# Moving the side rows' normalisation to ScalarE and staggering the side work of a fused transformer front

### Which function is being tuned?

```python
x = x + 0.5 * _L0_ffn_ref(_layernorm(x))      # 16 experts, top 2 by sigmoid scores, one shared expert
x = x + _L0_attn_ref(_layernorm(x))           # silu(q), silu(k), rotated; qk then v; layernorm; * u; @ Wout
x = x + 0.5 * _L0_ffn_ref(_layernorm(x))
x = x + 0.5 * _L1_ffn_ref(_layernorm(x))      # relu(x @ w1 + b1) @ w2 + b2
x = x + _L1_attn_ref(_layernorm(x))           # softmax attention: the kernel's second part, untouched
x = x + 0.5 * _L1_ffn_ref(_layernorm(x))

_layernorm: (x - m) / sqrt(v + eps)           # over the 128 elements of a row
```

### What was edited?

VectorE's `normalise` (subtract the mean, multiply by the reciprocal deviation, four pieces of 128x128) goes from VectorE to ScalarE, for the side rows and for the attention's output. ScalarE computes scale times x plus offset, so GpSimd works out the offset, minus mean times scale, with two more small operations. The side work starts a tile later, and its end (the output projection of ATT, the residual of both kinds) is done in the first tiles of the next slot. The MLP's down product runs two tiles behind its hidden product, where it ran one behind. The side statistics are cut in two parts, with the tile's first product between them, and the routing's steps in four parts, where there were three; the tiles of the preparation change.

```diff
 PREPARE = {
-    MLP: {"statistics": 0, "transpose": 2, "low": 2, "logits": 3, "first": 4, "second": 5, "weights": 6},
-    ATT: {"statistics": 1, "transpose": 3, "low": 4, "logits": 5, "first": 6, "second": 7, "weights": 8},
+    MLP: {"statistics": 2, "transpose": 4, "low": 4, "logits": 5, "scores": 6, "best": 6, "next": 7, "weights": 8},
+    ATT: {"statistics": 1, "transpose": 3, "low": 3, "logits": 4, "scores": 5, "best": 6, "next": 7, "weights": 8},
 }
...
+            def scale_offset(scale, off, tmp, mean_var, ready, value, done):
+                pool.wait_ge(ready.sem, value)
+                own.step(nc.gpsimd.tensor_tensor(tmp[:], mean_var[:, :, 1], w["eps"][:], ALU.add))
+                own.settle()
+                own.step(nc.gpsimd.tensor_tensor(scale[:], tmp[:], w["minus_half"][:], ALU.pow))
+                own.settle()
+                own.step(nc.gpsimd.tensor_tensor(off[:], mean_var[:, :, 0], scale[:], ALU.mult))
+                own.settle()
+                nc.gpsimd.tensor_scalar(off[:], off[:], -1.0, None, ALU.mult).then_inc(done.sem, 1)
...
             def side_start(m, i, k):
-                rsqrt(rstd_s[:], vpe_s, mv_s, smv_ready, smv_ready.at(i, k + 1), srstd_ready)
+                scale_offset(rstd_s, off_s, vpe_s, mv_s, smv_ready, smv_ready.at(i, k + 1), srstd_ready)
...
                         own.step(nc.gpsimd.tensor_tensor(ub[:], kvu[:, :, 2 * D:], w["lnb"][:], ALU.mult))
-                        rsqrt(rstd2[:], vpe2, mv2, mv2_ready, mv2_ready.at(i, a + 1), rstd2_ready)
+                        scale_offset(rstd2, off2, vpe2, mv2, mv2_ready, mv2_ready.at(i, a + 1), rstd2_ready)
...
             def scores(q, i):
...
+            def normalise(out, src, scale, off):
+                for t in range(T):
+                    ins = nc.scalar.activation(out[:, t], src[:, t], ACT.Identity, bias=off[:, t:t + 1],
+                                               scale=scale[:, t:t + 1])
+                return ins
+            def side_normalise(m, i, k):
+                act.wait_ge(srstd_ready.sem, srstd_ready.at(i, k + 1))
+                normalise(zs, xw[SIDE_BATCH[m]], rstd_s, off_s).then_inc(sz_ready.sem, 1)
+            def out_normalise(a, i):
+                act.wait_ge(rstd2_ready.sem, rstd2_ready.at(i, a + 1))
+                normalise(on, S[1], rstd2, off2).then_inc(on_ready.sem, 1)
...
                         nc.scalar.activation(cT[m % 2][:], Z[:], ACT.Copy).then_inc(cT_ready.sem, 1)
+                    if n == 0 and side == MLP:
+                        act.wait_ge(oT_mm.sem, oT_mm.at(i, nth(m - 1) + 1))
+                        nc.scalar.activation(oT[:], S[0][:], ACT.Copy).then_inc(oT_ready.sem, 1)
                     if n == 1 and side:
+                        side_normalise(m, i, m)
+                    if n == 2 and side:
                         side_high(i, m)
...
                         a = nth(m)
-                        if n == 3:
+                        if n == 4:
                             act.wait_ge(kvu_out.sem, kvu_out.at(i, T * (a + 1)))
...
                             nc.scalar.activation(qa[:], S[1][:], ACT.Silu, bias=w["bq"][:]).then_inc(qa_ready.sem, 1)
-                        if n == 8:
-                            act.wait_ge(oT_mm.sem, oT_mm.at(i, a + 1))
-                            nc.scalar.activation(oT[:], S[0][:], ACT.Copy).then_inc(oT_ready.sem, 1)
+                        if n == 7:
+                            out_normalise(a, i)
                     elif side == MLP:
-                        if 2 <= n < 2 + FT:
-                            hidden(m, n - 2, i)
+                        if 3 <= n < 3 + FT:
+                            hidden(m, n - 3, i)
                     if prepare:
...
             def step(ins):
...
-            def statistics(src, st, m, done):
+            def parts(src, st):
                 for t in range(T):
...
+            def total(st, m, done):
                 own.settle()
...
-            def normalise(out, src, m, r):
-                for t in range(T):
-                    ins = nc.vector.tensor_scalar(out[:, t], src[:, t], m[:, t, 0:1], r[:, t:t + 1],
-                                                  ALU.subtract, ALU.mult)
-                return ins
+            def statistics(src, st, m, done):
+                parts(src, st)
+                total(st, m, done)
...
-            def side_stats(m, i, k):
+            def side_parts(m, i):
                 dve.wait_ge(main_done.sem, main_done.at(i, m))
-                statistics(xw[SIDE_BATCH[m]], stats_s, mv_s, smv_ready)
-            def side_normalise(m, i, k):
-                dve.wait_ge(srstd_ready.sem, srstd_ready.at(i, k + 1))
-                normalise(zs, xw[SIDE_BATCH[m]], mv_s, rstd_s).then_inc(sz_ready.sem, 1)
+                parts(xw[SIDE_BATCH[m]], stats_s)
             def side_low(i, k):
...
-            def side_residual(m, i, k):
+            def mlp_residual(p, i):
+                dve.wait_ge(stored[p].sem, stored[p].at(i, 0))
+                nc.vector.scalar_tensor_tensor(out=xo[p][:], in0=S[0][:], scalar=0.5, in1=xb[:],
+                                               op0=ALU.mult, op1=ALU.add).then_inc(side_done.sem, 1)
+            def side_residual(m, i):
                 p = SIDE_BATCH[m]
-                dve.wait_ge(side_mm.sem, side_mm.at(i, k + 1))
-                dve.wait_ge(xb_ready.sem, xb_ready.at(i, k + 1))
+                dve.wait_ge(side_mm.sem, side_mm.at(i, m + 1))
+                dve.wait_ge(xb_ready.sem, xb_ready.at(i, m + 1))
                 if SIDE[m] == ATT:
-                    ins = nc.vector.tensor_tensor(xw[p][:], S[1][:], xb[:], ALU.add)
+                    nc.vector.tensor_tensor(xw[p][:], S[1][:], xb[:], ALU.add).then_inc(side_done.sem, 1)
                 else:
-                    dve.wait_ge(stored[p].sem, stored[p].at(i, 0))
-                    ins = nc.vector.scalar_tensor_tensor(out=xo[p][:], in0=S[0][:], scalar=0.5, in1=xb[:],
-                                                         op0=ALU.mult, op1=ALU.add)
-                ins.then_inc(side_done.sem, 1)
+                    mlp_residual(p, i)
+            def last_residual():
+                dve.wait_ge(side_mm.sem, side_mm.at(turns, 1))
+                dve.wait_ge(xb_ready.sem, xb_ready.at(turns, 1))
+                mlp_residual(SIDE_BATCH[1], turns)
...
-            def out_normalise(a, i):
-                dve.wait_ge(rstd2_ready.sem, rstd2_ready.at(i, a + 1))
-                normalise(on, S[1], mv2, rstd2).then_inc(on_ready.sem, 1)
-            def slot(m, i, side, prepare):
+            def slot(m, i, side, before, prepare):
                 a, steps = nth(m), PREPARE[side or MLP]
                 if side:
-                    side_stats(m, i, m)
+                    side_parts(m, i)
                 for n in range(NT):
-                    if side == ATT and n == 5:
+                    if side == ATT and n == 6:
                         mask_heads(a, i)
                     activated(m, n, i)
-                    if n > 0:
+                    if n == 0:
+                        if side:
+                            total(stats_s, mv_s, smv_ready)
+                        if before == MLP:
+                            side_residual(NM - 1 if m == 0 else m - 1, i - 1 if m == 0 else i)
+                    else:
                         routed(m, n, i)
-                    if side:
-                        if n == 0:
-                            side_normalise(m, i, m)
-                        if n == 1:
-                            side_low(i, m)
+                    if n == 1 and before == ATT:
+                        side_residual(m - 1, i)
+                    if n == 2 and side:
+                        side_low(i, m)
                     if side == ATT:
-                        if n == 2:
+                        if n == 3:
                             kvu_bias(a, (0, 1), i)
-                        if n == 3:
+                        if n == 4:
                             kvu_bias(a, (2, 3), i)
                             turn_keys(a, i)
-                        if n == 5:
+                        if n == 6:
                             out_stats(a, i)
-                        if n == 6:
-                            out_normalise(a, i)
-                        if n == 8:
-                            side_residual(m, i, m)
-                    if side == MLP and n == 7:
-                        side_residual(m, i, m)
                     if prepare:
...
                             logits(m + 1, i)
-                        if n == steps["first"]:
-                            routing_first(m + 1, i)
-                        if n == steps["second"]:
-                            routing_second(m + 1, i)
+                        if n == steps["scores"]:
+                            routing_scores(m + 1, i)
+                        if n == steps["best"]:
+                            routing_best(m + 1, i)
```

(54 more changed lines are left out.)

### Where does the old version spend its time?

One profiled execution on the slowest core, in us unless ns is written; L12 is line 12 of the kernel. 1 busy time (PEld: TensorE's weight loads), 2 busy tenths in 40 slices (PEclk: granted clock), 3 DMA queues, 4 the chain that ended last, 5 costly groups with the idle time before them and its releaser, 6 DMA issues. The chain is left out here.

```text
span 2206.3 us, 34328 instructions
## 1 busy us (share of the span) xinstructions
PE 1975.0 (90%) x12468; PEld 1349.3 (61%) x12468; DVE 1623.7 (74%) x4048; ACT 1103.5 (50%) x2019; POOL 647.2 (29%) x669
## 2 busy tenths in 40 slices
PE   3998899889988998899889947899999999999997
PEld 2777787777877877787778833344444444444443
DVE  5766776777667766776777517888888888888881
ACT  2333333333333333333333314888887778778875
POOL 3231323232313231323232121333333333333321
PEclk9999999999999999999999956999999999999999
DMA  3000000000000000000000012222222222222220
GB/s 119 6 10 10 1 11 10 10 1 10 11 10 1 10 11 10 1 11 10 10 1 5 6 53 88 85 78 87 78 78 78 78 84 91 78 78 78 74 72 10
DMA packets 49990, 85.80 MB, mean 39 GB/s; under 512 B 6752, under 2 KB 11104, under 8 KB 49760
## 3 DMA queue, kind: packets, MB, share of 16 engines
q1 hardware_dynamic: 47920, 81.85, 11.7%
q10 hardware_dynamic: 1904, 1.78, 0.3%
HBM read 49.26 MB, written 34.87 MB: 38 GB/s over the span
## 5 line engine op out<-in xcount | busy, mean ns | idle before, releaser
L1315 DVE TENSOR_REDUCE b_nm<-b_MX 128x1 f32<-128x512 f32 x1024 | 650.2, 684 | 101.0 <-PE b_MX L1430 92.7
L1206 ACT ACTIVATE b_pr<-b_ST 128x512 f32<-128x512 f32 x1024 | 550.1, 601 | 154.2 <-PE b_ST L1417 151.8
L383 ACT ACTIVATE s<-G 128x512 f32<-128x512 f32 x306 | 183.1, 598 | 432.7 <-PE G L685 423.7
L1430 PE MATMUL b_MX<-b_kt,b_qt 32*128 32x512 f32 x1024 | 350.1, 505 | 22.8 <-DMA b_qt<-staging 12.2
L690 PE MATMUL Y<-w_wd,h 128*128 128x128 f32 x2448 | 335.6, 281 | 8.6 <-DVE h L544 7.9
L1417 PE MATMUL b_ST<-b_qt,b_kt 32*128 32x512 f32 x1024 | 313.0, 496 | 20.0 <-ACT b_pr L1206 18.7
L690 PEld LDWEIGHTS Y<-w_wd,h 128*128 128x128 f32 x2448 | 315.7, 196 | 24.0 <-DVE h L544 13.3
L1417 PEld LDWEIGHTS b_ST<-b_qt,b_kt 32*128 32x128 f32 x1024 | 126.5, 183 | 319.5 <-ACT b_pr L1206 208.7
L535 DVE TENSOR_TENSOR su<-U,s 128x512 f32<-128x512 f32 x272 | 186.2, 685 | 161.4 <-ACT s L383 83.3
L1445 PE MATMUL b_PV<-b_pr,b_va 128*32 128x512 f32 x2048 | 275.4, 610 | 0.0
L544 DVE TENSOR_TENSOR h<-C,su 128x512 f32<-128x512 f32 x272 | 188.1, 692 | 9.3
(11 more groups left out here) (240 smaller groups left out, 3488.6 us busy)
## 6 DMA issues: line engine op xcount, KB each, us to landing
b_kt<-staging SPq DMA_DIRECT2D x64, 256.0 KB, 2.8
b_qt<-staging SPq DMA_DIRECT2D x64, 256.0 KB, 3.3
staging<-b_khi SPq DMA_DIRECT2D x32, 256.0 KB, 3.0
staging<-b_qhi SPq DMA_DIRECT2D x32, 256.0 KB, 3.2
xin<-in_x SPq DMA_DIRECT2D x17, 256.0 KB, 2.6
mid<-xo SPq DMA_DIRECT2D x17, 256.0 KB, 2.0
b_x<-mid SPq DMA_DIRECT2D x16, 256.0 KB, 2.8
staging<-b_klo SPq DMA_DIRECT2D x16, 256.0 KB, 3.0
```

Source lines behind the costliest of these rows:

```text
L383: nc.scalar.activation(sbuf_s[n % 2][:], G[n % 2][:], ACT.Silu).then_inc(act_done.sem, 1)
L1206: nc.scalar.activation(pr[k % 2][:, j], bank[:].rearrange("p a b -> p (a b)"), ACT.Exp, scale=SM_SCALE).then_inc(used["st"].sem, 1)
L1315: nc.vector.tensor_reduce(nm[g % 2][:, c:c + 1], bank[:].rearrange("p a b -> p (a b)"), AX.X, ALU.max).then_inc(used["mx"].sem, 1)
L1430: pe.matmul(flat(MX[place % MX_BANKS]), qt[g][rows_of(j), u // HG % T], flat(kt_[g])[rows_of(j)], start=True, stop=True).then_inc(made["mx ...
```

### What were the times without the change?

| what | value |
|---|---|
| time, median of 3 | 2205.02 us (2201.98 to 2205.13) |
| profiled execution | 2208.54 us, span 2206.3 us |
| TensorE matmul busy | 1975.0 us, 90% |
| VectorE busy | 1623.7 us, 74% |
| ScalarE busy | 1103.5 us, 50% |
| GpSimd busy | 647.2 us, 29% |
| from 20 to 1290 us (the front) | TensorE 1135.63 us of 1270 busy, VectorE 881.41, ScalarE 420.91, GpSimd 365.10, granted TensorE clock 0.98 |

### Faster or slower?

The kernel now needs 5.2% less time.

The kernel after takes 2090.01 us (median of four, 2087.74 to 2093.15), the kernel before 2205.07 us beside it: ratio 0.9477, 95% interval 0.9465 to 0.9489. The forecast was 2141 us, 2112 to 2178.

A forecast was written before the change was run, and what follows sets the result against it. TensorE's fixed list, held up by VectorE, bounds the front. Per 150 us, 4.5 (`zs`) plus about 4 (`su`) plus 1 less 1.5 give 8 us; 68 us over 1270 us, taken as 64: 2141 us, range 2112 to 2178.

The forecast's parts named there:

- The sum: In the front, 8 us saved in 150 us; over its 1270 us 68 us, of which 64 were taken.
- 1 for the rest: In the front, perhaps 1 us in 150 saved from waits other than those for `zs` and `su`.
- TensorE's list is the path, held up by VectorE: In the front, TensorE's fixed list sets the time; its matmuls are busy 135.63 of 150 us, 14.4 us idle.
- the wait for `zs` goes: In the front, TensorE's 4.5 us in 150 of waiting for the normalised side rows go whole.
- the place of the `su` wait: At a slot's start, `su` stands behind VectorE's 0.83 and 2.06 us; about 4 of 5.5 us in 150 go.
- TensorE's own work doesn't shrink: In the front, TensorE's work stays the same, so only its 14.4 us of idling in 150 can be gained.
- the ceiling: In the front, the most the change can gain: 14.4 us of idling in 150 us, 122 us in all.
- new waits of 1.5 us in 150 at the slot boundary: Where the MLP's slot gets attention's transposes and projection, new waits give back about 1.5 us in 150.
- The rival: Waits only move to the next slot's first tiles, 4 us per second slot; about 2235 us; slower given 0.08.
- ScalarE's four pieces: ScalarE's four normalising activations of 128x128, estimated at 0.27 us each, 1.1 us in all.
- off the path: ScalarE's added 1.1 us delay nothing, as ScalarE is busy for only 50.20 of 150 us.

### Why was the prediction wrong?

**The cause of the 115 us.** TensorE runs one fixed list, and VectorE was late for it at a few places in each pair of slots (one attention slot and one MLP slot). The change removes nearly all of these waits at once. A pair fell from 73.56 to 66.33 us. Of the 7.23 us, 4.66 are waits that the profile lists (6.48 to 1.82 us). About 0.94 are time under a reduced clock, taken from windows of 6 us with a mean granted clock below 0.99: 13.5 us in 14.42 pairs before, none after. The other 1.6 us go with the number of waits, below. The largest single source was a pile of VectorE's work near the end of attention slots: between the `h` of tile 6 and the `su` of tile 7 stood the normalisation of attention's output and the first half of the routing, 4.6 us, and TensorE waited 2.40 us each time, with half clock behind 8 of 14 of these waits. Moving one routing part of the finished kernel from tile 5 back to tile 6, with no instruction added, made it 68.2 us slower (2158.25 us).

**No part does it alone.** ScalarE's normalising on the old order gave 21.6 us, cutting the routing and moving one part a tile later 28.7 us, both together about the same as the cut alone (2178.10 us), and everything but ScalarE's normalising 38 us. Only all of it gives 115 us. In tiles 6 to 8 of attention slots the longest stretch between an `h` and the next `su` goes with this: 4.5 us in the kernel before and 3.9 to 4.7 us in the four runs whose longest wait of TensorE is 1.85 us or more, but 2.9 us in the kernel after and 2.6 us with the routing cut alone, whose longest waits are 0.9 us. With the cut alone TensorE's waits for the normalised side rows (`zs`) and for GpSimd's `z` stay as they were, 38.1 us in 1061.

**The sum against the traces.** In 150 us the prediction took 8 us and came to 2141 us: 4.5 for `zs`, the normalised side rows, 4 for `su`, 1 for the rest, less 1.5 for new waits. Measured per pair and scaled to 150 us, the change saved 14.7 us (7.23 of 73.56 us): 3.0 for `zs`, 4.3 for `su`, 3.2 for the rest (`z`, and `h` ahead of U), less 1.0 for longer waits for `h`, and 5.2 us that are no listed wait and that the prediction put at nothing. This last term is most of the miss: the waits alone, 4.66 us in each of 16 pairs, would give about 2130 us, inside the range (an estimate).

**Right: TensorE's list is the path, held up by VectorE; the wait for `zs` goes.** It fell from 26.2 us in 14.42 pairs to 5.4 us in 16, so by 1.48 of 1.82 us a pair. The added tile did that, not ScalarE's speed: with ScalarE normalising in the old tile the wait was 1.1 us in place of 0.9, and with VectorE normalising in the new tile at most 0.3. The 4.5 us were too much for it, as the 150 us that were read hold 5 of these waits, where 4.1 are the mean (29 in 14.42 pairs).

**Failed: the place of the `su` wait.** The prediction put the wait for the `su` that frees bank U behind VectorE's stop of 0.83 us and its normalisation of 2.06 us at a slot's start. The timeline has only 0.35 us of it there, in MLP slots. Of 38.6 us, 14 waits of 2.40 us stand at the end of attention slots, behind the output's normalisation and the routing. The prediction knew the waiter and the releaser and not the tile, and so it took the wrong part of the change for the main one: in the finished kernel, giving the side rows' normalisation back to VectorE costs 9 to 17 us, giving back the output's as well 60 to 68 us more. That its 4 us for `su` come near the 4.3 measured is luck.

**Failed: TensorE's own work doesn't shrink, so the 14.4 us of idling in 150 us are the ceiling.** This is the step that put the time outside the range. It is true of the instructions and not of the busy time. TensorE was busy for 1069.16 / 16 = 66.8 us of a pair and now for 64.4 us. The 14.7 us saved in 150 are already more than all of the idling, and 3.8 us of idling in 150 are left; that the whole gain of 115 us lies below the 122 us named as the ceiling says nothing for it. Half clock counts as busy, and so does the break that a wait makes. In the 2.40 us wait, 0.17 us more lie between the matmul before and the one after than the idle figure says (469.77 - 466.97 - 0.23 - 2.40), and the matmul after is followed at 0.34 us where 0.23 is the pace: 0.28 us for one wait. With 4.8 waits fewer a pair that makes 1.3 us, an estimate from this one wait, of the 1.6 left over. The mean granted clock of 0.99 read like full clock and hid the 0.94 us.

**Failed: new waits of 1.5 us in 150 at the slot boundary.** In the MLP slot that now begins with attention's transposes and projection, TensorE waits for neither. What is added stands elsewhere and is 1.0 us in 150: the waits for `h` ahead of a down product grew from 0.43 to 0.92 us a pair and stand at the end of attention slots. The rival (4 us lost in each second slot) did not come.

**Mis-sized: ScalarE's four pieces, and not quite off the path.** Forecast 1.1 us, measured 1.65 us for `zs` (the side rows) and 1.51 us for `on` (attention's output). The estimate was read from activations with no offset or scale taken from memory. The Trainium skill, "ScalarE: Activation LUTs", section "What ACT_TABLE_LOAD costs", gives 186 ns and 0.833 ns an element for an activation, 93 ns for each operand of that kind, and an overlap of 93 ns between neighbours; four pieces of 128 elements with two such operands make 1.64 us by it, an estimate. The trace agrees for `zs` (1.65 us); `on`, which is read from TensorE's output bank, takes 1.51. ScalarE is busy for only 64.79 of 150 us in the kernel after, but the mean hides one place. In tile 8 of attention slots its `s`, the activated gate, starts only when `on` is done:

```profile
429.02 1.51 ACT L383 ACTIVATE on<-S,off,rstd 128x128 f32<-128x128 f32 x4 [1.12 <-POOL off L320]
430.41 0.61 ACT L410 ACTIVATE s<-G 128x512 f32<-128x512 f32 x1
```

The gate product that `s` reads had ended at 429.79 us. VectorE idles 0.52 us for this `s`, and the `h` behind it is the one for which TensorE waits 0.92 us. So up to about 0.5 us a pair, an estimate from these rows, is still lost behind `on`; no run tested it.

### What carries over to other kernels?

Take the largest wait of the bottleneck engine to its place in the timeline before pricing a change: the wait table names who, the timeline says behind what. In an engine's fixed list look at what stands between two urgent operations, and beside what on its neighbour engine; several parts that each bring little may be needed together. Do the same for the engine that takes the work over: a low mean share of busy time doesn't say that the work hides where it is put. And don't take the idle time as the ceiling of a gain: here each wait removed also returned some 0.3 us of broken pipeline (an estimate from one wait), and some of the long ones the half clock behind them.

### What did the runs show of the hardware?

Some small VectorE operations that meet a GpSimd operation of 512 elements end with it. Of the routing's steps `hit`, elsewhere 0.22 us, took 1.31 us and `en`, elsewhere 0.18 us, took 1.18 us beside an `og` (GpSimd's work on attention's output) of 1.26 and 1.28 us, while reductions with one input kept 0.22 us beside the same `og`. The Trainium skill, "SBUF — State Buffer", section "Who interferes with whom", states that a VectorE operation with two inputs in SBUF, or in a 2-port mode, and a GpSimd operation that reads SBUF exclude each other for a whole instruction. The rows agree: `hit` begins at 467.29 us and ends at 468.60, the `og` beside it begins at 467.26 and ends at 468.52.

TensorE's granted clock fell to its lower level, 1.2 GHz (0.50 granted from 471 to 473 us in the kernel before), after part of the long waits and after none of the short ones. It was reduced behind 8 of the 14 waits of 2.40 us, 8 of the 15 waits of 3.15 us in the kernel after with one routing part moved to tile 6, and 11 of the 15 waits of 3.45 us in the kernel after with both normalisations given back to VectorE. The length of the wait alone doesn't decide it: in the run with both normalisations on ScalarE and nothing else, 5 of 15 waits of 2.65 us have it behind them, and with the routing cut as well 6 of 15 waits of 1.85 us. In the kernel after and in the run with the routing cut alone, whose longest waits are 0.92 and 0.9 us, no window of 6 us of the front was below 0.99.
